# Moving ScalarE's other operations behind the fourth exponential of each group, in an attention and feed-forward kernel

## The chip, the cores and the metric

The kernel runs on one core of a Trainium2 chip, in one launch. The metric is the device time in microseconds: the median of three runs, 1362.31 us (1361.13 to 1363.66). The trace comes from one further execution under the profiler.

## What is computed

The reference is one post-norm transformer layer in fp32 on 16 sequences of 512 rows of 256:

```
q, k, v = split_heads(x @ Wq + bq), ... k, ... v        # 16 heads of 16
scores  = q k^T / sqrt(16) + slope[head] * (key - key.T) # the bias depends on the key's place
x1 = layernorm(x + softmax(scores) v @ Wo + bo)
probs = softmax(x1 @ Wr.T)                               # 8 experts; always the last one
y  = (gelu(x1 @ W1[7] + b1[7]) @ W2[7] + b2[7]) * probs[:, 7:8]
out = layernorm(x1 + y)
```

## The kernel before, in words

There are two stages: attention for all 16 batches, then the feed-forward part. The change lies in the first.

**Slots and steps.** Attention is written as slots, one for each batch, from -1 (FIRST, only preparation) to 15 (LAST). A slot has 64 steps (STEPS), and every engine walks through the same steps in its own program order. In slot s the softmax of batch s runs, the projections (q, k, v) of later batches, the maxima of batch s + 1, and the output projection of batch s - 2. has_a, has_e, has_w and has_o say which of these a slot has. What stands at which step is written by hand in tables at the top of the file (lines 41 to 81): it is these tables that the change edits.

**A step** makes one block of 128 keys by 512 queries for one head: TensorE writes scores into one of two banks ps_exp (line 609), ScalarE takes their exponential into probs (line 868). A step's product waits until the exponential two steps before has freed its bank (line 608). Four steps are a group: one block of keys for four heads. At the second step of the next group TensorE multiplies those four blocks by the values (line 619), four heads side by side in ps_pv, and after four groups the context of four heads stands there and ScalarE copies it out (keep_context, line 870), before the next value product may start.

**Maxima.** For a stable exponential the row maxima of each batch's scores are needed ahead of it. At every even step TensorE makes scores of the other orientation for two heads (scores_for_max, line 623; 32 of them, n = 0 to 31, a batch) into one of two double banks ps_max, and VectorE reduces them (row_max, line 1014). MAX_FROM is the step from which those of the next batch start. The maxima of eight heads are turned on TensorE ("nm", line 699), negated and split by ScalarE and VectorE into m_parts, and moved by SP into rows of qs, where the score products of step 0 (heads 0 to 7) and step 32 (heads 8 to 15) read them.

**The side bank.** One bank, ps_side, serves all the rest in turn, in the order of the table USES: "v" (values, two uses), "wo" (output projection, two), "nm" (two), "proj" (q and k for two halves of the heads, four); in the last slot "wr" and "yt" for the second stage. Each entry gives the step by which the fill is complete. "proj" and "v" are filled in two parts, four steps apart (fill_part, line 659), "wo" and "nm" in one (fill, line 678). ScalarE and VectorE read the bank behind it (the two functions named read), and the next use waits for that read.

**High and low halves.** Products are made with fp32r operands split in two, a rounded high half and the rest. ScalarE makes the high half of the next input (input_high, at HIGH_AT) and of the context (context_high, at CTX_HIGH_AT), VectorE the low half of the input (input_low, at LOW_AT), GpSimd (POOL in the profile) that of the context (context_low, line 1282), which TensorE's "wo" fill waits for.

**Queues.** All transfers are issued by SP, strictly in its program order (slot, line 489): keys and queries are saved to DRAM and loaded back in another layout (save, load), contexts and their sums moved (move), reciprocals stored and widened, maxima moved (maxima). A wait there holds everything behind it. GpSimd scales the context when inv_wide has landed, adds a bias to x_res, makes ct_lo and then the deviations of the layer norm (slot, line 1286).

**The steps that the change touches:** keep_context at steps 2, 18, 34 and 50; the "v" copies behind 7 and 15; input_high behind 15 and 23; "nm" 1 behind 23 and "nm" 0 behind 55; "proj" behind 35, 43, 51 and 63; context_high behind 54 and 58; "wo" fills at 19 and 27, read by VectorE. In the last slot the first products of the second stage stand at PRODUCTS_AT, and VectorE splits its weights at SPLIT_WEIGHTS_AT.

```python
if has_e(s):
    exponential(s, e, u)
    if u % 16 == 2 and u > 16:
        keep_context(s, s, u // 16 - 1)
if u == 2 and has_w(s):
    keep_context(s - 1, s, GROUPS - 1)
```

Of the kernel before, what the change touches and what calls it, by code (L numbers as in the profile page):

```python
# [5 lines left out]
F32 = mybir.dt.float32  # L6
F32R = mybir.dt.float32r
ALU = mybir.AluOpType
# [30 lines left out]


STEPS = 64
MAX_FROM = 20

USES = ((7, "v", 0), (15, "v", 1), (19, "wo", 0), (23, "nm", 1), (27, "wo", 1),
        (35, "proj", 0), (43, "proj", 1), (51, "proj", 2), (55, "nm", 0), (63, "proj", 3),
        (3, "wr", 0), (7, "yt", 0), (11, "yt", 1))

IN_PARTS = ("proj", "v")
PART = 4

HIGH_AT = {15: 0, 23: 1}
LOW_AT = {17: 0, 25: 1}

STATS_AT = {33: 0, 49: 1}
MOMENTS_AT = {41: 0, 57: 1}
NORM_AT = {1: 0, 9: 1}

INVERT_AT = 17
CTX_HIGH_AT = {54: 0, 58: 1}

KEPT = 2
MOVES = 5 * 16
# [9 lines left out]

PRODUCTS_AT = {31 + 8 * i + 4 * c: (i, c) for i in range(4) for c in range(CH)}
ASIDE = {(-1, 3): ("wo", 0, BATCH), (-1, 4): ("wo", 1, BATCH), (0, 4): ("wo", 0, BATCH + 1), (0, 5): ("wo", 1, BATCH + 1)}

READ_BEHIND = {(-1, 3): (-1, -1), (-1, 4): (-1, 2)}
SPLIT_WEIGHTS_AT = {18: 0, 24: 1, 37: 2, 41: 3}
SECOND_BEHIND = ((2,), (), (3,), (4,), (), (5,), (), (6, 7))  # L80
EPILOGUE_BEHIND = (3, 5, 7)

# [53 lines left out]
def layers(nc, io, y1, out, q_parts_dram, k_parts_dram, rows_dram, inv_dram):  # L136
    with ExitStack() as ctx:
# [240 lines left out]
        def _(sync):  # L378
# [68 lines left out]
            def move(b, g):  # L447

                sync.wait_ge(ctx_kept, b * GROUPS + g + 1)

                wait(sync, ct_low, b - 1)
                for j in range(4):
                    row = (4 * g + j) * HEAD_DIM % P
                    sync.dma_start(ctx_rows[row:row + HEAD_DIM, b % 2, g // 2, :],
                                   ctx_t[32 * j:32 * j + HEAD_DIM, g % KEPT, :]).then_inc(ctx_moved[g % KEPT], 16)
                sync.dma_start(sums[b % 2][32 * g:32 * g + 32, :],
                               ctx_t[HEAD_DIM:P:32, g % KEPT, :].rearrange("j (a n) -> j a n", n=SUMS)).then_inc(ctx_moved[g % KEPT], 16)
# [31 lines left out]
            def slot(s, e):  # L489
                more = within(s, 0, BATCH - 2)  # L490
                if has_a(s - 1):
                    save(s + 1, 1, 1)
                if has_w(s):
                    move(s - 1, GROUPS - 1)
                if more:

                    wait(sync, exp_full, s * STEPS)
                    load(s + 1, 1 - e, 1, which=(0,))
                if has_o(s - 1):
                    keep(s - 3)  # L500
                if has_w(s):
                    store_reciprocals(s - 1)
                if has_e(s):
                    move(s, 0)
                    maxima(s, e, 1)
                if has_a(s):
                    sync.wait_ge(xt_low, s * 2 + 6)
                    if s + 3 < BATCH:
                        sync.dma_start(xt[:], xt_view[s + 3]).then_inc(x_in, 16)
                if has_w(s):  # L510
                    if has_o(s):
                        sync.wait_ge(side_read, used(s, "wo", 1))
                    sync.dma_start(x_res[:], x_view[s - 1]).then_inc(xres_in, 16)
                    widen(s - 1)
                if more:
                    load(s + 1, 1 - e, 1, which=(1,))
                if s == BATCH - 2:
                    load_feed_forward()
                if has_e(s):
                    move(s, 1)  # L520
                if has_a(s):
                    save(s + 2, 0, 0)
                    save(s + 2, 0, 1)

                    wait(sync, exp_full, s * STEPS + STEPS // 2)
                    if s != FIRST:
                        load(s + 2, e, 0, which=(0,))
                if has_e(s):
                    move(s, 2)
                if has_a(s):  # L530
                    save(s + 2, 1, 0)
                if within(s, -1, BATCH - 2):
                    maxima(s, 1 - e, 0)
                if has_a(s):
                    load(s + 2, e, 0, which=(0, 1) if s == FIRST else (1,))
                if s == BATCH - 2:
                    load_first_rows()

# [50 lines left out]
        def _(pe):  # L589
# [69 lines left out]
            def fill_part(kind, i, s, part):  # L659

                if part == 0:
                    wait(pe, side_read, used(s, kind, i) - 1)
                if kind == "proj":
                    if part == 0:
                        pe.wait_ge(xt_low, s * 2 + 6)
                    k, f = i % 2, i // 2
                    at = slice(f * P, (f + 1) * P)
                    nc.tensor.matmul(ps_side[:], w_hi[:, k, part, at], xt_hi[:, part], start=part == 0, stop=False)  # L668
                    nc.tensor.matmul(ps_side[:], w_hi[:, k, part, at], xt_lo[:, part], start=False, stop=False)  # L669
                    last = nc.tensor.matmul(ps_side[:], w_lo[:, k, part, at], xt_hi[:, part], start=False, stop=part == CH - 1)  # L670
                if kind == "v":
                    t = slice((2 * i + part) * P, (2 * i + part + 1) * P)
                    last = three_products(ps_side[:, part * DIM:(part + 1) * DIM], [
                        (xt_hi[:, c, t], xt_lo[:, c, t], w_hi[:, 2, c], w_lo[:, 2, c]) for c in range(CH)])
                if part == 1:
                    last.then_inc(side_full, 1)

            def fill(kind, i, s):
# [12 lines left out]
                    for t in range(TILES):  # L691
                        last = nc.tensor.transpose(ps_side[:, t * P:(t + 1) * P], y_turn[0][:, t, i * P:(i + 1) * P], ident[:])
                if kind == "wo":
                    pe.wait_ge(ct_low, s - 1)
                    for h in range(2):
                        t = slice((2 * i + h) * P, (2 * i + h + 1) * P)
                        last = three_products(ps_side[:, h * DIM:(h + 1) * DIM], [
                            (ct_hi[:, c, t], ct_lo[:, c, t], w_hi[:, 3, c], w_lo[:, 3, c]) for c in range(CH)])
# [161 lines left out]
        def _(act):  # L860
# [12 lines left out]
                nc.scalar.activation(ctx_t[:, g % KEPT, :], ps_pv[:], ACT.Copy).then_inc(ctx_kept, 1)  # L873

            def context_high(i, w):
                if i == 0:
                    act.wait_ge(ctx_scaled, w + 1)

                    if w > 0:
                        act.wait_ge(side_full, used(w + 1, "wo", 1))  # L880
                nc.scalar.activation(ct_hi[:, i], ctx_rows[:, w % 2, i], ACT.Copy).then_inc(ct_high, 1)  # L881

            def input_high(i, b):
# [50 lines left out]
            def slot(s, e):  # L934
                for u in range(STEPS):
                    if has_e(s):
                        exponential(s, e, u)
                        if u % 16 == 2 and u > 16:
                            keep_context(s, s, u // 16 - 1)
                    if u == 2 and has_w(s):  # L940
                        keep_context(s - 1, s, GROUPS - 1)
                    for kind, i in uses_at(s, u):
                        if kind in ("proj", "v", "nm", "yt"):
                            read(kind, i, s, e)
                    if u in CTX_HIGH_AT and has_w(s):
                        context_high(CTX_HIGH_AT[u], s - 1)
                    if s == FIRST and u in SECOND_AT and SECOND_AT[u][1]:
                        second_projection(SECOND_AT[u][0])
                    if u in HIGH_AT and has_a(s):
                        input_high(HIGH_AT[u], s + 2)  # L950
# [305 lines left out]
        def _(pool):  # L1256
# [22 lines left out]
                pool.wait_ge(inv_landed, w * 32 + 32)  # L1279
                nc.gpsimd.tensor_tensor(ctx_rows[:, w % 2], ctx_rows[:, w % 2], inv_wide[:], ALU.mult).then_inc(ctx_scaled, 1)  # L1280

            def context_low(w):
                pool.wait_ge(ct_high, w * 2 + 2)
                nc.gpsimd.tensor_tensor(ct_lo[:], ctx_rows[:, w % 2], ct_hi[:].bitcast(F32), ALU.subtract).then_inc(ct_low, 1)  # L1284

            def slot(s, e):
                if has_w(s):
                    scale(s - 1)
                    add_bias(s - 1)
                    context_low(s - 1)  # L1290
                if has_o(s):
                    deviations(s - 2)

            slots(pool, slot)

            def f_slot(s, e, has_n, has_f):
                n = s + 1
                if has_n:
                    for i in range(0, HC, 2):

                        pool.wait_ge(h_high, count(n * HC + i + 1))
                        nc.gpsimd.tensor_tensor(h_lo[1 - e][:, i, :], act_out[:, i % 4, :], h_hi[1 - e][:, i, :].bitcast(F32),  # L1302
                                                ALU.subtract).then_inc(h_low[0], 1)
                        if isinstance(s, int) and s == 0 and i == 0:
                            context_low(BATCH - 1)
                if isinstance(s, int) and s < 1:
                    deviations(BATCH - 1 + s)
                if isinstance(s, int) and s < 0:
# [62 lines left out]
```

## Time and profile before

| | us |
|---|---|
| median of the runs | 1362.31 (1361.13 to 1363.66) |
| the profiled execution | 1359.38 |
| its span, first to last instruction | 1357.6 |
| a repeating attention slot | 55.39 |
| first exponential's product | 58.93 |
| end of slot 15 | 939.60 |

A window's row gives, for a stretch of the span, how long each engine was busy in it (with the count of its instructions), TensorE's granted clock as a share, and the share and rate of the transfers. Busy time of TensorE is modelled, since its products overlap: what a group of steps takes is better read from the starts of its score products (line 609) in the timeline. PE is TensorE's products, PEld its weight loads, DVE VectorE, ACT ScalarE, POOL GpSimd, SPq the queue of SP. A timeline row has start, duration, what ran, and in brackets the idle time of that engine before it with what ended it; x2 means that two in a row are merged. Slot 8 runs from 500.00 to 555.39, and slots 2 to 13 repeat it.

### The profile page before, as it was taken

What the parts mean: (1) busy time and instruction counts of PE and PEld (TensorE: products, weight loads), DVE (VectorE), ACT (ScalarE), POOL (GpSimd) and SP (SyncE); (2) the same over time, 40 slices, a digit from 0 to 9 for tenths busy, and PEclk for the clock granted to TensorE, in tenths of its full rate; (3) what the DMA queues carried; (4) which work ended last, traced back from release to release, by engine and by line L of the source; (5) the groups of instructions that cost most, each with busy time, mean ns of one, the idle gap of its engine ahead of it and who ended that gap; (6) DMA issues with size and microseconds to landing.
All of it is one profiled execution on the core that took longest, in us unless ns stands there. A gap on an engine that the chain in (4) does not pass through costs nothing.

```text
span 1357.6 us, 23142 instructions
## 1 busy us (share of the span) xinstructions
PE 1311.9 (97%) x8071; PEld 768.3 (57%) x8071; DVE 1037.5 (76%) x1539; ACT 837.4 (62%) x1491; POOL 240.1 (18%) x183
## 2 busy tenths in 40 slices
PE   4899999999999999999999999899999999999997
PEld 3434344443444444444444344344889999999997
DVE  5888888888888888888888888882865665665665
ACT  2278777777777777777777777776333333433331
POOL 0000202112011121120211202113522222222221
PEclk8699999999999999999999999999999999999999
DMA  6865768668677586676856867631231121121120
GB/s 194 149 133 106 165 120 170 127 126 171 137 153 154 129 162 137 135 157 138 160 135 122 170 127 156 135 118 47 64 109 47 46 93 46 46 93 46 47 92 31
DMA packets 119059, 159.29 MB, mean 117 GB/s; under 512 B 20488, under 2 KB 64920, under 8 KB 118936
## 3 DMA queue, kind: packets, MB, share of 16 engines
q1 hardware_dynamic: 118976, 158.22, 52.8%
q8 instruction: 48, 0.79, 0.3%
q14 instruction: 35, 0.29, 0.1%
HBM read 97.34 MB, written 50.99 MB: 109 GB/s over the span
## 4 chain that ended last, share of the span: by engine, by line
PE 90%; DVE 3%; ACT 3%; issue 1%; SPq 1%; DMA 1%; POOL 0%; POOLq 0%; DVEq 0%; ACTq 0%
PE ps_exp L609 20%; PE ps_pv L619 19%; PE ps_max L823 13%; PE ps_max L800 13%; PE ps_max L638 7%; PE ps_side L668 4%; PE ps_side L595 3%; PE ps_side L596 2%; PE ps_side L597 2%; PE ps_side L670 2%; PE ps_side L669 2%; ACT probs L868 1%; PE ps_pv L781 1%; DVE mx L1017 1%; PE ps_exp L766 1%
## 5 line engine op out<-in xcount | busy, mean ns | idle before, releaser
L868 ACT ACTIVATE probs<-ps_exp 128x512 f32<-128x512 f32 x1024 | 568.5, 598 | 205.0 <-PE ps_exp L609 200.3
L1017 DVE TENSOR_REDUCE mx<-ps_max 128x2 f32<-128x1024 f32 x512 | 616.6, 1217 | 84.9 <-PE ps_max L638 84.4
L609 PE MATMUL ps_exp<-qs,ks 52*128 52x512 f32 x1024 | 409.0, 462 | 13.7 <-ACT probs L868 11.7
L638 PE MATMUL ps_max<-ks,qs 50*128 50x512 f32 x1024 | 372.2, 456 | 11.1 <-DVE mx L1017 8.0
L609 PEld LDWEIGHTS ps_exp<-qs,ks 52*128 52x128 f32 x1024 | 163.5, 184 | 336.8 <-ACT probs L868 296.3
L619 PE MATMUL ps_pv<-probs,vals 128*32 128x512 f32 x2048 | 274.3, 608 | 1.2 <-ACT probs L868 1.2
L982 ACT ACTIVATE act_out<-ps_max,b 128x512 f32<-128x512 f32 x128 | 88.1, 691 | 174.4 <-PE ps_max L800 173.4
L823 PE MATMUL ps_max<-w,h_hi 128*128 128x256 f32 x1024 | 191.6, 286 | 0.1
L800 PE MATMUL ps_max<-xt_hi,w 128*128 128x512 f32 x512 | 182.2, 401 | 2.8 <-DVE xt_lo L1194 2.6
L823 PEld LDWEIGHTS ps_max<-w,h_hi 128*128 128x128 f32 x1024 | 161.1, 190 | 4.2 <-DVE ffn L1151 0.3
L638 PEld LDWEIGHTS ps_max<-ks,qs 50*128 50x128 f32 x1024 | 148.6, 189 | 20.1 <-DVE mx L1017 14.2
L1280 POOL TENSOR_TENSOR ctx_rows<-ctx_rows,inv_wide 128x1024 f32<-128x1024 f32 x16 | 38.2, 2386 | 646.0 <-DMA inv_wide<-inv_dram 646.0
L823 PE MATMUL ps_max<-w,h_lo 128*128 128x256 f32 x512 | 144.8, 283 | 0.0
L1211 DVE CAST h_hi<-act_out 128x512 fp32r<-128x512 f32 x128 | 57.1, 448 | 101.9 <-ACT act_out L982 101.3
L1302 POOL TENSOR_TENSOR h_lo<-act_out,h_hi 128x512 fp32r<-128x512 f32 x64 | 83.0, 1297 | 226.5 <-DVE h_hi L1211 226.5
L800 PEld LDWEIGHTS ps_max<-xt_hi,w 128*128 128x128 f32 x512 | 96.4, 188 | 22.8 <-issue 3.4
L800 PE MATMUL ps_max<-xt_lo,w 128*128 128x512 f32 x256 | 100.5, 393 | 0.0
L823 PEld LDWEIGHTS ps_max<-w,h_lo 128*128 128x128 f32 x512 | 97.2, 190 | 0.0
L619 PEld LDWEIGHTS ps_pv<-probs,vals 128*32 128x32 f32 x2048 | 40.3, 108 | 81.6 <-issue 79.4
L1284 POOL TENSOR_TENSOR ct_lo<-ctx_rows,ct_hi 128x1024 fp32r<-128x1024 f32 x16 | 38.1, 2380 | 146.6 <-ACT ct_hi L881 146.6
L668 PE MATMUL ps_side<-xt_hi,w_hi 128*128 128x512 f32 x112 | 56.3, 503 | 0.0
L982 ACT ACT_TABLE_LOAD x16 | 20.5, 1283 | 52.7 <-PE ps_max L800 52.7
(138 smaller groups left out, 1468.2 us busy)
## 6 DMA issues: line engine op xcount, KB each, us to landing
qs<-q_parts_dram SPq DMA_DIRECT2D x186, 128.0 KB, 4.2
ks<-k_parts_dram SPq DMA_DIRECT2D x186, 128.0 KB, 5.6
q_parts_dram<-q_parts SPq DMA_DIRECT2D x64, 256.0 KB, 3.5
k_parts_dram<-k_parts SPq DMA_DIRECT2D x64, 256.0 KB, 4.8
rows_to_turn<-attn_out SPq DMA_DIRECT2D x18, 512.0 KB, 4.6
xt<-in_inputs_turned SPq DMA_DIRECT2D x16, 512.0 KB, 3.8
ctx_rows<-ctx_t SPq DMA_DIRECT2D x256, 32.0 KB
x_res<-in_L_attn_inputs SPq DMA_DIRECT2D x16, 512.0 KB, 5.5
```

The costliest lines, as they stand in the source:

```text
L595: nc.tensor.matmul(out, l_hi, r_hi, start=i == 0, stop=False)
L609: nc.tensor.matmul(ps_exp[u % 2][:], ks[e][low:low + ROWS_EXP, c, kt * P:(kt + 1) * P], qs[e][low:low + ROWS_EXP, c, :], start=True, stop= ...
L619: last = nc.tensor.matmul(ps_pv[32 * j:32 * j + 32, :], vals[e][:, kt, 4 * g + j, :], probs[:, 4 * (tick % 2) + j, :], start=kt == 0, stop ...
L638: last = nc.tensor.matmul(ps_max[n % 2][:, odd, :], qs[e][low:low + ROWS_MAX, c, qt * P:(qt + 1) * P], ks[e][low:low + ROWS_MAX, c, :], st ...
L668: nc.tensor.matmul(ps_side[:], w_hi[:, k, part, at], xt_hi[:, part], start=part == 0, stop=False)
L800: last = nc.tensor.matmul(bank, l[:, c, i * P:(i + 1) * P], r[:, c, :], start=c == 0 and k == 0, stop=c == CH - 1 and k == 2)
L823: last = nc.tensor.matmul(ps_2[t % 2][:, t // 2, :], l[e][:, c, ts], r[:, c, :], start=c == 0 and l is h_hi and r is w2_hi, stop=c == HC - ...
L868: nc.scalar.activation(probs[:, u % 8, :], ps_exp[u % 2][:], ACT.Exp).then_inc(exp_done, 1)
L982: nc.scalar.activation(act_out[:, i % 4, :], bank, ACT.Gelu, bias=b1[:, i:i + 1]).then_inc(f1_act, 1)
L1017: nc.vector.tensor_reduce(mx[:, c // 4, qt, :].rearrange("p (o c) -> p o c", o=2)[:, :, c % 4:c % 4 + 1], ps_max[n % 2][:], AX_X, ALU.max) ...
L1211: nc.vector.tensor_copy(h_hi[1 - e][:, i, :], act_out[:, i % 4, :]).then_inc(h_high, 1)
L1302: nc.gpsimd.tensor_tensor(h_lo[1 - e][:, i, :], act_out[:, i % 4, :], h_hi[1 - e][:, i, :].bitcast(F32), ALU.subtract).then_inc(h_low[0], 1)
```

## The change

The tables get other steps, and the code around them follows:

- keep_context goes behind steps 3, 19, 35 and 51 (KEEP_AT).
- input_high goes to steps 19 and 27, input_low to 22 and 29.
- context_high's first half goes to step 59, its second to step 11 of the next slot; each waits for the scaled context and for the last "wo" fill. GpSimd's context_low is split in two halves to match, the second at the start of its next slot, the first behind the deviations; waits for ct_low count halves.
- In USES, "proj" 0 goes from 35 to 31, "wo" 1 from 27 to 35, "nm" 0 from 55 to 47, "proj" 2 from 51 to 55. The parts of a "proj" fill wait each for its own half of xt_lo.
- The maxima of the next batch start at step 14 instead of 20.
- On SP the second half of a load of keys goes ahead of the xt and x_res transfers, widen and save(s + 2, 0, 0) ahead of move(s, 1), x_res behind it; save(s + 2, 1, 0) goes to the end of a slot, the maxima for f = 0 ahead of move(s, 2).
- In the last slot the eight half products go to other steps, and the first two weight splits come earlier.

```diff
-MAX_FROM = 20
-
-USES = ((7, "v", 0), (15, "v", 1), (19, "wo", 0), (23, "nm", 1), (27, "wo", 1),
-        (35, "proj", 0), (43, "proj", 1), (51, "proj", 2), (55, "nm", 0), (63, "proj", 3),
+MAX_FROM = 14
+
+USES = ((7, "v", 0), (15, "v", 1), (19, "wo", 0), (23, "nm", 1), (31, "proj", 0),
+        (35, "wo", 1), (43, "proj", 1), (47, "nm", 0), (55, "proj", 2), (63, "proj", 3),
         (3, "wr", 0), (7, "yt", 0), (11, "yt", 1))
...
-HIGH_AT = {15: 0, 23: 1}
-LOW_AT = {17: 0, 25: 1}
+HIGH_AT = {19: 0, 27: 1}
+LOW_AT = {22: 0, 29: 1}
...
+KEEP_AT = 3
...
-CTX_HIGH_AT = {54: 0, 58: 1}
+CTX_HIGH_AT = (59, 11)
...
-PRODUCTS_AT = {31 + 8 * i + 4 * c: (i, c) for i in range(4) for c in range(CH)}
+PRODUCTS_AT = {u: (i // CH, i % CH) for i, u in enumerate((27, 31, 39, 43, 47, 51, 55, 59))}
...
-SPLIT_WEIGHTS_AT = {18: 0, 24: 1, 37: 2, 41: 3}
+SPLIT_WEIGHTS_AT = {13: 0, 16: 1, 37: 2, 41: 3}
...
-                wait(sync, ct_low, b - 1)
+                wait(sync, ct_low, 2 * (b - 1))
...
                 if has_e(s):
                     move(s, 0)
                     maxima(s, e, 1)
+                if more:
+                    load(s + 1, 1 - e, 1, which=(1,))
                 if has_a(s):
                     sync.wait_ge(xt_low, s * 2 + 6)
                     if s + 3 < BATCH:
                         sync.dma_start(xt[:], xt_view[s + 3]).then_inc(x_in, 16)
                 if has_w(s):
+                    widen(s - 1)
+                if has_a(s):
+                    save(s + 2, 0, 0)
+                if has_e(s):
+                    move(s, 1)
+                if s == BATCH - 2:
+                    load_feed_forward()
+                if has_w(s):
                     if has_o(s):
                         sync.wait_ge(side_read, used(s, "wo", 1))
                     sync.dma_start(x_res[:], x_view[s - 1]).then_inc(xres_in, 16)
-                    widen(s - 1)
-                if more:
-                    load(s + 1, 1 - e, 1, which=(1,))
-                if s == BATCH - 2:
-                    load_feed_forward()
-                if has_e(s):
-                    move(s, 1)
                 if has_a(s):
-                    save(s + 2, 0, 0)
                     save(s + 2, 0, 1)
 
                     wait(sync, exp_full, s * STEPS + STEPS // 2)
-                    if s != FIRST:
+                    if s == FIRST:
+                        save(s + 2, 1, 0)
+                    else:
                         load(s + 2, e, 0, which=(0,))
+                if within(s, -1, BATCH - 2):
+                    maxima(s, 1 - e, 0)
                 if has_e(s):
                     move(s, 2)
                 if has_a(s):
-                    save(s + 2, 1, 0)
-                if within(s, -1, BATCH - 2):
-                    maxima(s, 1 - e, 0)
-                if has_a(s):
                     load(s + 2, e, 0, which=(0, 1) if s == FIRST else (1,))
+                    if s != FIRST:
+                        save(s + 2, 1, 0)
...
-                    if part == 0:
-                        pe.wait_ge(xt_low, s * 2 + 6)
+                    pe.wait_ge(xt_low, s * 2 + 5 + part)
...
-                        if u % 16 == 2 and u > 16:
+                        if u % 16 == KEEP_AT and u > 16:
                             keep_context(s, s, u // 16 - 1)
-                    if u == 2 and has_w(s):
+                    if u == KEEP_AT and has_w(s):
                         keep_context(s - 1, s, GROUPS - 1)
...
-                    if u in CTX_HIGH_AT and has_w(s):
-                        context_high(CTX_HIGH_AT[u], s - 1)
+                    if u == CTX_HIGH_AT[1] and has_w(s - 1):
+                        context_high(1, s - 2)
+                    if u == CTX_HIGH_AT[0] and has_w(s):
+                        context_high(0, s - 1)
+                    if s == LAST and u == STEPS - 1:
+                        context_high(1, s - 1)
...
-            def context_low(w):
-                pool.wait_ge(ct_high, w * 2 + 2)
-                nc.gpsimd.tensor_tensor(ct_lo[:], ctx_rows[:, w % 2], ct_hi[:].bitcast(F32), ALU.subtract).then_inc(ct_low, 1)
+            def context_low(i, w):
+                pool.wait_ge(ct_high, w * 2 + i + 1)
+                nc.gpsimd.tensor_tensor(ct_lo[:, i], ctx_rows[:, w % 2, i], ct_hi[:, i].bitcast(F32), ALU.subtract).then_inc(ct_low, 1)
 
             def slot(s, e):
+                if has_w(s - 1):
+                    context_low(1, s - 2)
                 if has_w(s):
                     scale(s - 1)
                     add_bias(s - 1)
-                    context_low(s - 1)
                 if has_o(s):
                     deviations(s - 2)
+                if has_w(s):
+                    context_low(0, s - 1)
+                if s == LAST:
+                    context_low(1, s - 1)
```

## Rows read from the trace of the kernel before

**Rows 1.** Windows by slot (1, 8, 14, 15): us, busy of each engine, clock, transfers.

```profile
113.57:167.41 53.84, 52.88 (x313) 21.66 (x313) 43.81 (x42) 42.70 (x81) 7.12 (x3) 1.00 0.67 135
500.00:555.39 55.39, 55.09 (x337) 24.04 (x337) 47.79 (x56) 42.71 (x81) 8.34 (x6) 1.00 0.72 147
832.36:886.22 53.86, 49.07 (x313) 20.44 (x313) 44.66 (x51) 39.78 (x76) 8.02 (x6) 1.00 0.65 138
886.22:939.60 53.38, 50.27 (x275) 20.68 (x275) 26.02 (x36) 39.25 (x74) 8.66 (x6) 1.00 0.28 85
```

**Rows 2.** Waits in slot 8: who for whom, us in total, times, longest.

```profile
PEld ps_exp L609 <- ACT probs L868: 18.0, 30, 0.9
...
DVE mx L1017 <- PE ps_max L638: 5.5, 14, 0.8
```

**Rows 3.** Timeline of TensorE, slot 8: first score products of steps 4, 8 and 12.

```profile
503.23 0.49 PE L609 MATMUL ps_exp<-qs,ks 52*128 52x512 f32 x1
...
506.83 0.49 PE L609 MATMUL ps_exp<-qs,ks 52*128 52x512 f32 x1
...
510.04 0.50 PE L609 MATMUL ps_exp<-qs,ks 52*128 52x512 f32 x1
```

**Rows 4.** Timeline of ScalarE, slot 8: exponential of step 2, copies behind steps 2 and 7.

```profile
502.20 0.60 ACT L868 ACTIVATE probs<-ps_exp 128x512 f32<-128x512 f32 x1 [0.43 <-PE ps_exp L609]
502.69 0.60 ACT L873 ACTIVATE ctx_t<-ps_pv 128x512 f32<-128x512 f32 x1
...
506.94 0.60 ACT L925 ACTIVATE vals<-ps_side 128x512 f32<-128x512 f32 x1
```

**Rows 5.** Timeline of TensorE, slot 8: "wo" fill, step 20; steps 28 and 32.

```profile
515.96 0.38 PE L595 MATMUL ps_side<-w_hi,ct_hi 128*128 128x256 f32 x1
...
517.57 0.49 PE L609 MATMUL ps_exp<-qs,ks 52*128 52x512 f32 x1
...
524.83 0.50 PE L609 MATMUL ps_exp<-qs,ks 52*128 52x512 f32 x1
...
528.06 0.50 PE L609 MATMUL ps_exp<-qs,ks 52*128 52x512 f32 x1
```

**Rows 6.** Timeline of TensorE, slot 8: "nm" fill of step 55; steps 56 and 60.

```profile
547.25 0.60 PE L703 MATMUL ps_side<-ident,mx 128*8 128x128 f32 x4
547.78 0.50 PE L609 MATMUL ps_exp<-qs,ks 52*128 52x512 f32 x1
...
551.76 0.50 PE L609 MATMUL ps_exp<-qs,ks 52*128 52x512 f32 x1
```

**Rows 7.** Timeline of TensorE, slot 8: side product of step 47; step 48.

```profile
540.45 0.50 PE L668 MATMUL ps_side<-xt_hi,w_hi 128*128 128x512 f32 x1
541.35 0.50 PE L609 MATMUL ps_exp<-qs,ks 52*128 52x512 f32 x1
```

**Rows 8.** Timeline of VectorE, slot 8: reductions of step 28, of steps 44 and 46.

```profile
525.61 1.23 DVE L1017 TENSOR_REDUCE mx<-ps_max 128x2 f32<-128x1024 f32 x1
...
539.60 2.35 DVE L1017 TENSOR_REDUCE mx<-ps_max 128x2 f32<-128x1024 f32 x2
```

**Rows 9.** Timeline of SP, slot 8: move(8, 0) and the maxima's rows for step 32.

```profile
516.86 2.66 SPq L454 DMA_DIRECT2D ctx_rows<-ctx_t  x4
519.57 0.59 SPq L456 DMA_DIRECT2D sums<-ctx_t  x1
522.03 2.49 SPq L440 DMA_DIRECT2D qs<-m_parts  x4
```

**Rows 10.** Timelines of VectorE, SP and TensorE, slot -1 and start of slot 0.

```profile
27.14 0.69 DVE L1074 TENSOR_TENSOR xt_lo<-xt,xt_hi 128x512 fp32r<-128x512 f32 x1 [5.64 <-ACT xt_hi L889]
...
54.93 2.61 SPq L440 DMA_DIRECT2D qs<-m_parts  x4
...
58.93 0.50 PE L609 MATMUL ps_exp<-qs,ks 52*128 52x512 f32 x1 [1.22 <-DMA qs<-m_parts]
```

**Rows 11.** Timeline of GpSimd at 959.69; line 1158 on VectorE: ns min/median/max, first and last start.

```profile
959.69 2.39 POOL L1266 TENSOR_TENSOR x_res<-x_res,bo 128x1024 f32<-128x1024 f32 x1
...
L1158 DVE SCALAR_TENSOR_TENSOR f_out<-ffn,gate,residual_rows x64: 483/485/2115, 960.2 to 1350.1; 128x256 f32<-128x256 f32 x64
```

More of the change, by code:

```diff
@@ L693, in fill @@
                 if kind == "wo":
-                    pe.wait_ge(ct_low, s - 1)
+                    pe.wait_ge(ct_low, 2 * (s - 1))
                     for h in range(2):
@@ L875, in context_high @@
             def context_high(i, w):
[L876 to L880, printed above, removed]
+                act.wait_ge(ctx_scaled, w + 1)
+                if w > 0:
+                    act.wait_ge(side_full, used(w + 1, "wo", 1))
                 nc.scalar.activation(ct_hi[:, i], ctx_rows[:, w % 2, i], ACT.Copy).then_inc(ct_high, 1)
@@ L1304, in f_slot @@
                         if isinstance(s, int) and s == 0 and i == 0:
-                            context_low(BATCH - 1)
+                            context_low(0, BATCH - 1)
+                            context_low(1, BATCH - 1)
                 if isinstance(s, int) and s < 1:
```

## The prediction

> **What bounds the kernel now.** I read the windows by slot first (a slot is one pass of 64 steps, 55.39 us where it repeats). In such a slot TensorE counts 55.09 of 55.39 us busy, VectorE 47.79, ScalarE 42.71, at the full granted clock [rows 1]. So TensorE bounds the attention stage, but its busy time hides waits: the table of waits has its weight load held 18.0 us in one slot by ScalarE's exponentials, mostly behind products still running [rows 2]. How much of that is lost shows only in the timeline, by the time from one group of four steps to the next.
>
> A group with a value copy behind its fourth exponential runs from 506.83 to 510.04, 3.21 us; the one with a context copy behind its third runs from 503.23 to 506.83, 3.60 [rows 3]. ScalarE takes operations 0.49 us apart, exponential at 502.20, copy at 502.69 [rows 4]. Behind the third exponential the copy makes the fourth late, and two steps on TensorE wants the bank that it frees. Behind the fourth, the side product of that step gives ScalarE time, and the copy at 506.94 costs nothing. So about 3.2 is the floor, and each operation in the wrong place costs 0.39. Worst is the group that has ct_hi behind its third and the maxima's copy behind its fourth exponential, and the next one, with the second ct_hi close behind: 547.78 to 551.76, 3.98, 0.77 over the floor [rows 6].
>
> **The floor of a slot.** A group with a part of a value's fill takes 3.21 [rows 3], one with a part of a projection 3.23 (524.83 to 528.06) [rows 5]; 16 of 3.22 are 51.5. From the fill's start to the next exponential's product an ordinary fourth step takes 0.90 (540.45 to 541.35) [rows 7], a "wo" step 1.61 (515.96 to 517.57) [rows 5], so 0.7 more, twice, and an "nm" step 0.53 (547.25 to 547.78) [rows 6], so 0.37 less, twice. Sum 51.5 + 1.4 - 0.74 = 52.2. So 55.39 - 52.2 = 3.2 us of a slot are waits on ScalarE, the most that the rearranging can remove there.
>
> **The change, part by part.** No product, copy or transfer is added to the attention stage but POOL's ct_lo, now two halves.
>
> ScalarE's moves. keep_context goes from steps 2, 18, 34, 50 to 3, 19, 35, 51; the xt_hi copies from 15 and 23, where they shared a group, to 19 and 27; ct_hi from 54, 58 to 59 and step 11 of the next slot. At 19 two operations share a group, but the "wo" fill, 0.7 longer, covers the second. Gain 3.2.
>
> Less what comes new:
> - *keep_context at 3 and 51.* The next value product waits for it. A copy ends 0.49 + 0.60 behind the start of the fourth exponential [rows 4]. Bounds 0 (the value copy in the same place) and 0.39 (the copy in the old one) each; nearer to the first, 0.05 each, 0.1. At 19 and 35 the "wo" fill covers it.
> - *nm0 at 47, maxima from 14.* Its fill needs maximum 15, reduced at step 44, two steps behind the read of proj 1 (step 43 before and after). Before, the reduction that stands there starts at 539.60 [rows 8]; with half of the 2.35 that two take it ends by 540.8. A fill at 47 starts at 540.45 [rows 7]. So TensorE waits about 0.4, once a slot. Queued behind it is everything of TensorE; VectorE's next maximum is late by as much, and its bank is wanted only four steps on.
> - *proj 0 from 27 to 31, input_low at 29.* The low half is now behind the reduction of step 28. That starts at 525.61 [rows 8], half of 2.35 for it, then 0.69 for the low half [rows 10]: 527.5. The fill's second part starts 0.90 ahead of the group's end [rows 7], 528.06 [rows 5], at 527.16: 0.3, once a slot.
> - *short "nm" groups.* An ordinary group hides its copy just so; one shorter by 0.37 hides less of it. For nm1 at 23, between 0 and 0.37, I take 0.25; at 47 the wait of 0.4 covers it.
> - *VectorE.* The two reductions and the reads of each group fit: 47.79 us of work [rows 1], and of the idle 7.6 only 5.5 are for maxima [rows 2], so 2.1 for ScalarE's half of a read: 49.9 in a slot of 53.3. Cost 0; were this cover gone, each late reduction would hold a maximum's product, up to 1.2.
> - *SP.* A slot's transfers keep their number. Key loads move ahead of the xt, x_res and inv_wide transfers, since maxima start six steps earlier; inv_wide comes later, but only ct_hi at 59 wants what scale makes of it. maxima(f=1) follow nm1's read as before: 522.03 to 524.52 [rows 9], and from the start of the kernel landing is about 1.4 behind the last issue (54.93 + 2.61 to 58.93) [rows 10]. That is 525.9 against 528.06, where step 32 wants them [rows 5]. The stretch 23 to 32 loses the "wo" fill and its waits, some 0.9, and the read comes 0.4 later, so of 2.1 some 0.8 are left. Cost 0.
> - *POOL.* A half of ct_lo at step 11 is due at 19, scale and add_bias stay in the middle, deviations now go ahead of ct_lo. Cost 0, for nothing of it is wanted within 3 us.
>
> Per slot: -3.2 + 0.1 + 0.4 + 0.3 + 0.25 = -2.1 (rounded). Twelve equal slots, 2 to 13: -25.2.
>
> The others: slot 1 has no "wo" to hide the pair at 19, which costs two times 0.49 less the slack, about 0.7: -1.4 of its 53.84. Slot 0 has neither "wo" nor ct_hi to win on: 0. Slot 14 (53.86) has four keeps at 0.39 and about 1.1 on ct_hi, less 0.3 in each of three groups without a side product: -1.8. Slot 15 (53.38) likewise, with both ct_hi in crowded groups: -2.0 [rows 1].
>
> Slot -1, ahead of the first exponential. VectorE paces it. Before, it idled 5.64 us up to 27.14 for the high half of xt [rows 10]; now five maxima stand ahead of that wait. But three more maxima, 1.2 each, must go ahead of the first exponential, and on SP the maxima's rows stand behind a save that needs second_projection 2, at step 52 still. The first exponential's product, at 58.93 [rows 10], moves between -2 and +4; I take +2, for the wait that it had (1.22) was on those rows.
>
> Sum: -25.2 - 1.4 - 1.8 - 2.0 + 2.0 = -28.4. The profiled execution took 1359.38: 1331.0. It lies 2.9 under the median of the runs, 1362.31, so 1334. The FFN stage keeps its time.
>
> **A row that speaks against the change.** While POOL's add of 959.69 runs for 2.39, VectorE's first f_out of 960.2, which reads two operands in SBUF, takes 2.12; the median of 64 such is 0.49 [rows 11]. In the attention stage VectorE's input_low reads two SBUF operands, and both it and POOL's halves move. But scale waits for inv_wide, which SP sends only behind the xt transfer that waits for both input_low, and the half at step 11 is over by about 15: they can't meet, and I count 0.
> The Trainium skill, "SBUF — State Buffer", section "SBUF: two separate sides", calls the port pair of VectorE and GpSimd an exclusive lock, held for a whole instruction. The row agrees; by that rule a meeting would cost VectorE up to a whole POOL instruction, and it is one way to the second rival's time.
>
> **Rivals.**
> - *The new waits don't appear* (nm0 and proj 0 meet finished work, the start gains): 14 slots of 0.7 to 1.0 and 2 to 4 at the start, 12 to 18 us better, about 1320. Against it: both waits follow from rows that don't move. Chance 0.14.
> - *VectorE becomes the bound.* With 49.9 of 53.3 spoken for, one late operation a slot (a meeting with POOL, or nm0's wait passed on) may not be won back: 1 us in 12 slots, about 1346. For it: idle time ahead of VectorE's maxima is only 5.5 a slot now [rows 2]. Chance 0.14.
> - *Slower: the maxima's rows land late at step 32.* SP is one queue, and ahead of them stands move(s, 0), five issues from 516.86, 3.25 us [rows 9], whose copy goes to step 19. If it made them 4 us later than I take, 3.2 beyond the 0.8 left would be lost in 14 slots: +45 - 28 = +17, 1379. It decides from 0.8 + 31/14, some 3 us late. Against it: from step 19 to nm1's read are four steps and more, and five issues fit into these. Chance 0.06.
> - *It does not do what it says.* TensorE's waits only change places, since products per slot are the same: 1362. Against it: groups at 3.21 exist. Chance 0.04.
>
> **How the numbers follow.** The forecast has 0.62. The range 1320 to 1347 takes in the first two rivals and the bounds of the start. Under or over 0.2% (2.7 us, about what this kernel's measurement tells from no change): faster 0.90, same 0.04, slower 0.06.
>
> **What would show it.** Right: slots of about 53.3; groups with keep_context and ct_hi at 3.2 to 3.3; a wait on the maxima of 0.4 at the nm fill of step 47, one on xt_lo of 0.3 at step 31; first exponential near 61. Wrong: groups still at 3.6; VectorE with no idle time ahead of its maxima; a wait of TensorE for qs<-m_parts in every slot.

## The result, and the profile after

The changed kernel takes **1331.16 us** (median of 4 runs, 1330.76 to 1331.49) against 1361.81 of the kernel before (median of 4 runs): a ratio of 0.977 (95% interval 0.976 to 0.979). The forecast was 1334.0, in a range of 1320 to 1347.

Windows of the changed kernel, slots 1, 8, 14 and 15 and what follows them, with the columns of [rows 1]:

```profile
115.32:167.26 51.94, 50.35 (x314) 20.61 (x314) 43.78 (x42) 42.25 (x80) 6.04 (x3) 1.00 0.67 145
487.79:541.30 53.51, 52.81 (x337) 23.01 (x336) 47.63 (x56) 42.83 (x81) 8.57 (x6) 1.00 0.72 153
808.25:859.85 51.60, 47.84 (x313) 20.29 (x313) 44.62 (x51) 39.41 (x76) 8.58 (x6) 1.00 0.67 165
859.85:910.58 50.73, 49.32 (x269) 20.86 (x269) 24.88 (x37) 38.95 (x75) 8.56 (x6) 1.00 0.24 72
910.58:1329.10 418.52, 406.56 (x2712) 373.08 (x2712) 266.21 (x667) 150.83 (x210) 115.66 (x105) 0.99 0.19 63
```

Counts of instructions and the busy times of VectorE and ScalarE in slot 8 stand as before; TensorE counts 2.3 us less busy time for as many products. So no work went away, only waits inside TensorE's modelled busy time. The whole 28.5 us between the two spans (1357.6 to 1329.1) is accounted for:

| | before | after | difference | forecast |
|---|---|---|---|---|
| first exponential's product at | 58.93 | 59.86 | +0.93 | +2.0 |
| slot 0 | 54.64 | 55.47 | +0.83 | 0 |
| slot 1 | 53.84 | 51.93 | -1.91 | -1.4 |
| slots 2 to 13 | 664.95 | 640.99 | -23.96 | -25.2 |
| slot 14 | 53.86 | 51.60 | -2.26 | -1.8 |
| slot 15 | 53.38 | 50.73 | -2.65 | -2.0 |
| the second stage | 418.00 | 418.52 | +0.52 | 0 |
| sum | | | -28.5 | -28.4 |

Where it came from shows in the starts of score products in slot 8, steps 4, 8 and 12, as in [rows 3]:

```profile
491.02 0.50 PE L616 MATMUL ps_exp<-qs,ks 52*128 52x512 f32 x1
...
494.24 0.50 PE L616 MATMUL ps_exp<-qs,ks 52*128 52x512 f32 x1
...
497.48 0.49 PE L616 MATMUL ps_exp<-qs,ks 52*128 52x512 f32 x1
```

The group from step 4 took 3.60 us and takes 3.22; the next keeps its 3.2. ScalarE's timeline has the reason, against [rows 4]:

```profile
489.98 1.08 ACT L874 ACTIVATE probs<-ps_exp 128x512 f32<-128x512 f32 x2 [0.43 <-PE ps_exp L616]
490.95 0.61 ACT L879 ACTIVATE ctx_t<-ps_pv 128x512 f32<-128x512 f32 x1
491.62 1.08 ACT L874 ACTIVATE probs<-ps_exp 128x512 f32<-128x512 f32 x2
```

Third and fourth exponential now run together, the context copy behind them, and the next exponential starts on its product. The two new waits of the forecast are there, on TensorE at steps 31 and 47:

```profile
513.62 0.50 PE L674 MATMUL ps_side<-xt_hi,w_hi 128*128 128x512 f32 x1 [0.25 <-DVE xt_lo L1083]
...
527.85 0.60 PE L709 MATMUL ps_side<-ident,mx 128*8 128x128 f32 x4 [0.46 <-DVE mx L1026]
```

The waits of slot 8, against [rows 2]: who for whom, us in total, times, longest.

```profile
PEld ps_exp L616 <- ACT probs L874: 15.5, 23, 0.8
...
DVE mx L1026 <- PE ps_max L645: 3.5, 10, 0.5
```

ScalarE holds TensorE's score products 23 times instead of 30, and VectorE, whose work did not grow but whose slot is shorter, has 3.5 us of its maxima waits left instead of 5.5.

### The profile page after: what moved, and what is told of

Same layout as the page of the kernel before. It is cut to its first block, busy times and chain, and to the rows that moved or that the text cites. A ratio compares the mean times of both kernels' runs of the same rounds, so it can differ in the third digit from the quotient of the medians.

```text
span 1329.1 us, 23172 instructions
## 1 busy us (share of the span) xinstructions
PE 1278.9 (96%) x8071; PEld 753.7 (57%) x8071; DVE 1036.5 (78%) x1539; ACT 838.6 (63%) x1491; POOL 244.5 (18%) x199
## 4 chain that ended last, share of the span: by engine, by line
PE 83%; DVE 13%; ACT 2%; DMA 1%; issue 1%; SPq 1%; POOL 0%; POOLq 0%; DVEq 0%; ACTq 0%
PE ps_exp L616 16%; PE ps_pv L626 16%; PE ps_max L806 13%; PE ps_max L829 13%; DVE mx L1026 7%; PE ps_max L645 6%; PE ps_side L602 4%; PE ps_side L674 3%; PE ps_side L603 2%; PE ps_side L604 2%; PE ps_side L676 2%; PE ps_side L675 2%; DVE xt_lo L1083 1%; PE ps_pv L787 1%; PE ps_exp L772 1%; PE ps_side L709 1%
## 5 line engine op out<-in xcount | busy, mean ns | idle before, releaser
L874 ACT ACTIVATE probs<-ps_exp 128x512 f32<-128x512 f32 x1024 | 555.0, 594 | 163.5 <-PE ps_exp L616 160.7
L616 PE MATMUL ps_exp<-qs,ks 52*128 52x512 f32 x1024 | 384.7, 453 | 6.3 <-ACT probs L874 5.9
L616 PEld LDWEIGHTS ps_exp<-qs,ks 52*128 52x128 f32 x1024 | 158.9, 185 | 297.8 <-ACT probs L874 263.4
L1293 POOL TENSOR_TENSOR ct_lo<-ctx_rows,ct_hi 128x512 fp32r<-128x512 f32 x32 | 41.5, 1299 | 174.7 <-ACT ct_hi L886 174.7
```

What stands on the lines that cost most here:

```text
L616: nc.tensor.matmul(ps_exp[u % 2][:], ks[e][low:low + ROWS_EXP, c, kt * P:(kt + 1) * P], qs[e][low:low + ROWS_EXP, c, :], start=True, stop= ...
L874: nc.scalar.activation(probs[:, u % 8, :], ps_exp[u % 2][:], ACT.Exp).then_inc(exp_done, 1)
```

## The experiments

Each kernel is the changed one with the edit shown, timed against the kernel before on the same chip. Three chips were used, and the medians of the kernel before on them lie between 1361.97 and 1363.24 us. Differences to the changed kernel are between medians of separate series of runs, so a difference of a few us is read from the steps of the trace and not from the medians alone.

**1. The context copy back behind the third exponential.**

```diff
-KEEP_AT = 3
+KEEP_AT = 2
```

> The changed kernel with keep_context back behind the third exponential (steps 2, 18, 34, 50), all else as changed. My theory: a copy behind the third exponential costs 0.39 us only where the fourth step has no longer fill to cover it. At 18 and 34 the wo fill of steps 19 and 35 covers it, so steps 2 and 50 alone pay: 0.78 in each of some 14 slots, with a little more in slots 0 and 1 that have no wo: 10 to 14 us slower than the changed kernel (about 1342 to 1345), groups of steps 4 and 52 later by 0.39, those of 20 and 36 unmoved. Rival A, every copy costs its 0.39 wherever it stands: four a slot, 20 to 23 us slower. Rival B, the transfers' order and the maxima brought the gain and the copies' places nothing: within 2 us.

Measured 1343.41 us (1343.14 to 1345.59), ratio 0.985 (0.980 to 0.990): 12.2 over the changed kernel, inside the theory's numbers and far from both rivals. In the timeline of this kernel ScalarE and TensorE at steps 2 to 5 of slot 8 read:

```profile
497.50 0.60 ACT L874 ACTIVATE probs<-ps_exp 128x512 f32<-128x512 f32 x1 [0.42 <-PE ps_exp L616]
498.00 0.59 ACT L879 ACTIVATE ctx_t<-ps_pv 128x512 f32<-128x512 f32 x1
498.48 1.78 ACT L874 ACTIVATE probs<-ps_exp 128x512 f32<-128x512 f32 x3
```

```profile
498.52 0.50 PE L616 MATMUL ps_exp<-qs,ks 52*128 52x512 f32 x1
...
499.13 0.49 PE L616 MATMUL ps_exp<-qs,ks 52*128 52x512 f32 x1
...
500.55 0.50 PE L616 MATMUL ps_exp<-qs,ks 52*128 52x512 f32 x1
```

Exponential, copy and exponential start 0.5 apart; TensorE's step 4 takes 0.61 instead of 0.34 and step 5 1.42 instead of 1.32. That is 0.37 a group, and 0.36 at steps 52 and 53. At steps 20 and 36, behind the "wo" fills, step 4's price is absent (0.34): a longer side product covers the copy even in the wrong place. Of the 12.4 us between the two spans, 10.6 stand in slots 1 to 14 (8.2 in slots 2 to 13, 1.6 in slot 1, which has no "wo", 0.8 in slot 14). The other 1.8 come ahead of slot 1 and are not all the copies': the first exponential's product is 0.79 later already, where the edit moves nothing.

**2. The other operations as well.** ct_hi and the second xt_hi copy one step earlier:

```diff
-HIGH_AT = {19: 0, 27: 1}
+HIGH_AT = {19: 0, 26: 1}
-KEEP_AT = 3
+KEEP_AT = 2
-CTX_HIGH_AT = (59, 11)
+CTX_HIGH_AT = (58, 10)
```

> As the run with keep_context back behind the third exponential, and ct_hi at 58 and 10 and the second xt_hi at 26 as well: three more copies a slot moved one step ahead, from the fourth to the third exponential of their group, none with a wo fill behind it. My theory: three more times 0.39 in 12 to 14 slots, 13 to 16 us slower than that run, 24 to 30 slower than the changed kernel, which is nearly all of its gain over the kernel before. Rival B, places of copies don't matter: within 2 us of the changed kernel. If the cost doesn't add up (one late exponential makes up for the next), clearly under 20.

Measured 1356.20 (1354.73 to 1357.37), ratio 0.994 (0.991 to 0.996): 12.8 over experiment 1, a little under the 13 to 16 expected, 25.0 over the changed kernel. Slot 8 takes 55.04 us; steps 4, 12, 28, 52 and 60 take 0.59 to 0.64 instead of 0.34, and the wait at step 31 goes. That xt_hi is earlier is not the reason: VectorE's low half still starts directly behind the reduction of step 28, 25.8 us into the slot, where the changed kernel has 25.1:

```profile
521.98 3.55 DVE L1026 TENSOR_REDUCE mx<-ps_max 128x2 f32<-128x1024 f32 x3
525.45 0.68 DVE L1083 TENSOR_TENSOR xt_lo<-xt,xt_hi 128x512 fp32r<-128x512 f32 x1
```

But step 31 starts at 26.28 instead of 25.19, because steps 28 and 29 are 0.39 longer and the fill comes that much later. So 0.30 of the price at step 28 is paid back at once, in each of slots 2 to 13; three times 0.39 less 0.30 is 0.87 a slot, and 0.83 was measured there. The place of these operations, with nothing else undone, is worth 25 of the 30.7 us, after that repayment.

**3. The second low half earlier.**

```diff
-LOW_AT = {22: 0, 29: 1}
+LOW_AT = {22: 0, 27: 1}
```

> The changed kernel with VectorE's second input_low one reduction earlier (step 27 instead of 29, so ahead of the reduction of step 28). My theory: the second part of proj 0 at step 31 waits 0.30 us a slot for this low half (1.53 against 1.23), because it stands behind a reduction; ahead of it the wait goes: 14 slots of 0.30, 4 us faster than the changed kernel (about 1327), step 31 back at 1.23. Rival: the reduction of step 28, now 0.5 us later, hands the wait on to a product of the maxima, and the time stays within 1 us.

Measured 1325.11 (1324.55 to 1326.38), ratio 0.971 (0.967 to 0.975): 6.0 better than the changed kernel, more than the 4 expected. Step 31 is back at 1.23 us from 1.53, which is 0.3 in each of 14 slots, 4.2. The rest is outside that wait: the span is 6.3 shorter, 1.2 of it in the second stage (417.3 against 418.5). That isn't the edit's: experiments 5 and 8 have 417.4 there with other edits. The changed kernel's execution has a granted clock of 0.50 from 912.5 to 915.9, at the start of that stage, and the executions of experiments 3 and 8 have 1.00 in the same place, so a us of the second stage is scatter between executions. Some 0.5 more stand ahead of slot 1, where executions differ by that much and more (experiment 1).

**4 and 5. The start of the maxima, from both sides.**

```diff
-MAX_FROM = 14
+MAX_FROM = 12
```

> The changed kernel with the next batch's maxima from step 12 instead of 14, so that maximum 15 is reduced ahead of the read of proj 1 at step 43. My theory: the nm fill of step 47 now starts without its wait (the step takes 1.38, 0.53 over the 0.85 of the nm fill at 23), but the group then is as short as that of step 23 and pays 0.23 for its copy: 0.3 gained in each of 14 slots, less about 1.2 for one more maximum ahead of the first exponential: 2 to 4 us faster than the changed kernel. Rival: the fill waits for the side bank (the read of proj 1) and not for the maximum: no gain, about 1 us slower.

Measured 1328.23 (1327.75 to 1330.25), ratio 0.974 (0.970 to 0.978), 2.9 better than the changed kernel. Step 47 takes 0.86 instead of 1.38, and steps 48 and 49 take 0.47 and 1.43 instead of 0.34 and 1.32: of the 0.52 saved, 0.24 come back, as the forecast said of a short "nm" group.

```diff
-MAX_FROM = 14
+MAX_FROM = 16
```

> The changed kernel with the next batch's maxima from step 16 instead of 14: the opposite dose to the run from step 12. My theory, the nm fill of step 47 waits for the reduction of maximum 15, now that of step 46, which stands one reduction (1.14 us) further behind the read of proj 1: 14 slots of 1.0 to 1.15 more, 12 to 15 us slower than the changed kernel (about 1345), the step of 47 at about 2.5, with perhaps 1 us won back before the first exponential. Rival, the start of the maxima only shifts work: within 3 us.

Measured 1349.28 (1348.33 to 1352.06), ratio 0.990 (0.987 to 0.993): 18.1 worse than the changed kernel, more than expected. The row of the nm product in slot 8 of this kernel:

```profile
538.78 0.60 PE L709 MATMUL ps_side<-ident,mx 128*8 128x128 f32 x4 [1.59 <-DVE mx L1026]
```

Step 47 takes 2.52 us as expected, 1.14 more, and slots 2 to 13 are about 1.1 longer each; the rest is at the start (first product at 60.82 instead of 59.86, slot 0 1.07 longer), in slot 1 (1.17) and in slot 14 (2.65, with a stretch of 3.4 us at a granted clock of 0.50 in it). Two steps later cost 1.1 us a slot, nearly a whole reduction, and two steps earlier gain 0.28: the change stands close to the edge.

**6. The old order of SP's queue.** All else as changed.

```diff
-                if more:
-                    load(s + 1, 1 - e, 1, which=(1,))
...
-                    widen(s - 1)
-                if has_a(s):
-                    save(s + 2, 0, 0)
-                if has_e(s):
-                    move(s, 1)
...
                     sync.dma_start(x_res[:], x_view[s - 1]).then_inc(xres_in, 16)
+                    widen(s - 1)
+                if more:
+                    load(s + 1, 1 - e, 1, which=(1,))
...
+                if has_e(s):
+                    move(s, 1)
                 if has_a(s):
+                    save(s + 2, 0, 0)
```

The save, the move and the maxima of the slot's end stand in their old order too.

> The changed kernel with SP's transfers in the old order within a slot (the key load for heads 8 to 15 behind the xt, x_res and inv_wide transfers, a save ahead of the maxima's rows); the steps of all engines as changed. My theory: the rearranging of the queue earns nothing by itself but is a condition: in the old order the key load is issued only behind x_res, which waits for the read of wo 1 (now step 35), and lands about 2 to 3 us after step 46 wants it for maximum 16; TensorE waits there in every slot: 25 to 45 us slower than the changed kernel. Rival: the loads have slack as before and the order is worth nothing: within 3 us of the changed kernel.

Measured 1487.11 (1483.35 to 1495.91), ratio 1.091 (1.086 to 1.097): 156 over the changed kernel, more than three times what was expected. SP's timeline, slot 8 (557.13 to 621.94), and TensorE's at step 46:

```profile
588.96 0.38 SPq L516 DMA_DIRECT2D x_res<-in_L_attn_inputs  x1
589.44 1.29 SPq L473 DMA_DIRECT2D inv_wide<-inv_dram  x2
590.78 2.80 SPq L432 DMA_DIRECT2D ks<-k_parts_dram  x6
```

```profile
604.61 0.80 PE L641 MATMUL ps_max<-ks,qs 50*128 50x512 f32 x2 [8.11 <-DMA ks<-k_parts_dram]
605.21 0.62 PE L612 MATMUL ps_exp<-qs,ks 52*128 52x512 f32 x1
```

The x_res transfer waits until the "wo" fill of step 35 has been read, and the keys of heads 8 to 15 stand behind it. They are issued 33.6 us into the slot; step 46 wants them at 38.9 for maximum 16, and gets them at 47.5. (In the kernel before, the same order issued them at 527.48, 27.5 into slot 8, and maximum 16 stood at step 52.) The windows of the wait and of what follows it:

```profile
602.99:605.00 2.01, 0.39 (x2) 0.39 (x3) 0.00 (x0) 0.00 (x0) 2.01 (x1) 0.50 0.53 147
605.00:612.21 7.21, 7.21 (x26) 2.49 (x24) 4.92 (x6) 3.85 (x7) 0.23 (x1) 0.52 0.85 143
612.21:621.94 9.73, 9.73 (x59) 3.76 (x59) 7.62 (x9) 7.55 (x14) 2.52 (x3) 1.00 0.31 95
```

After 8 idle us TensorE works at a granted clock of 0.52, near 1.2 GHz, for 7 us, and only then at full speed. Steps 47 to 51 take 7.04 us instead of 4.62, among them step 49 with 2.42 instead of 1.32. Step 46 is 8.87 longer and these five 2.42, and that is the whole of what slot 8 lost (64.80 against 53.51).

**7. Both gains together.** MAX_FROM = 12 and LOW_AT = {22: 0, 27: 1}.

> The changed kernel with maxima from step 12 and the second input_low at step 27 together. My theory: the two waits (xt_lo at step 31, maximum 15 at step 47) stand in different groups and don't share cover, so the gains add: 6.0 from the one and 2.9 from the other, about 1322 us, slots of about 52.8. Rival: VectorE is now near its bound (50 of 52.8 us), one wait comes back elsewhere, and the time is that of the earlier input_low alone, 1325.

Measured **1322.26** (1320.66 to 1324.39), ratio 0.970 (0.966 to 0.973): 8.9 better than the changed kernel, the sum of 6.0 and 2.9, and the best of all. Its slot takes 52.76 us; over slots 2 to 13 a slot is on average 0.64 shorter than in the changed kernel, and experiments 3 and 4 had gained 0.34 and 0.29. In its profile slot 15 takes 53.80 against 50.81 in experiment 3, with a stretch of 8 us at a granted clock of 0.57 and no wait ahead of it of the size seen in experiment 6; why is open.

**8 and 9. Which part of the queue's order it was.** Experiment 6 with the load of keys alone put back ahead:

```diff
                     maxima(s, e, 1)
+                if more:
+                    load(s + 1, 1 - e, 1, which=(1,))
```

> The old order of SP's queue in the changed kernel, but with the key load of heads 8 to 15 ahead of the xt, x_res and inv_wide transfers as in the changed kernel. Theory: the 156 us of the old order were the key load (TensorE waited 115.6 us for ks in 15 slots, and worked at half clock behind each wait), so about 150 of them go. What stays is the order at the slot's end: the rows of maxima for step 0 stand behind a save that waits for the query part read at step 55, about 48.9 us into the slot; save 1.1, rows 2.5 and 1.4 to land make 53.9 against a slot of 53.4, so 0.5 to 1 us of 14 slots is waited for qs<-m_parts: 1337 to 1347, and slots of 53.9 to 54.5. Rival: the key load is all, and the rows of maxima meet their step: 1330 to 1334, slots of 53.4. Second rival: order and keys are not separable, the time stays over 1400.

Measured 1330.84 (1329.85 to 1330.92), ratio 0.978 (0.976 to 0.979): the time of the changed kernel. The theory falls and its first rival holds. The moves of save, maxima, x_res and widen bring nothing that can be measured; the key load is all. The theory had the save at 48.9 us into the slot; SP's timeline, slot 8 from 487.62, has it at 47.9 and the rows issued by 51.5:

```profile
535.50 1.08 SPq L419 DMA_DIRECT2D q_parts_dram<-q_parts  x2
536.63 2.51 SPq L443 DMA_DIRECT2D qs<-m_parts  x4
```

Then the changed kernel with that load alone put back, behind xt and inv_wide but still ahead of x_res:

```diff
                     maxima(s, e, 1)
-                if more:
-                    load(s + 1, 1 - e, 1, which=(1,))
...
                     widen(s - 1)
+                if more:
+                    load(s + 1, 1 - e, 1, which=(1,))
```

> The changed kernel with only the key load of heads 8 to 15 put back behind the xt and inv_wide transfers (x_res stays behind it). Theory: in the old order what made the keys late is the wait of x_res for the wo fill of step 35 (issue at 33.7 us into the slot, landing at 47). Without that wait ahead of it the load is issued at about 29 to 32 us into the slot and lands some 4 to 8 later, 36 to 40, against step 46 at 38.9, which wants it: 0 to 1 us in each of 14 slots, 1331 to 1345, and no stretch at half clock. Rival: the two transfers of half a megabyte ahead of it make it late by themselves, as in the old order: slots of 58 and over, 1400 or more.

Measured 1402.99 (1393.42 to 1410.78), ratio 1.028 (1.022 to 1.034): 72 over the changed kernel, and the theory falls here as well. SP issues the keys early enough, in slot 8 from 535.21, and TensorE still waits:

```profile
561.00 0.39 SPq L512 DMA_DIRECT2D xt<-in_inputs_turned  x1
561.49 1.29 SPq L473 DMA_DIRECT2D inv_wide<-inv_dram  x2
562.82 2.80 SPq L432 DMA_DIRECT2D ks<-k_parts_dram  x6
```

```profile
578.11 0.54 PE L645 MATMUL ps_max<-ks,qs 50*128 50x512 f32 x2 [3.56 <-DMA ks<-k_parts_dram]
```

From the last issue (565.62) to the product is 12.5 us. Step 46 waits 4.06 us more than it should, and behind it the windows show the half clock again:

```profile
574.30:578.40 4.10, 0.54 (x3) 0.29 (x3) 0.81 (x1) 0.60 (x1) 0.00 (x0) 1.00 1.08 189
578.40:584.60 6.20, 6.20 (x24) 2.05 (x23) 4.08 (x6) 3.08 (x6) 2.37 (x1) 0.50 0.95 204
```

So it isn't the "wo" wait alone. A megabyte (one transfer of 512 KB and two of 256 KB in the table of transfers) ahead of the keys on the same queue is enough; with the "wo" wait and x_res ahead of them as well it was 156.

The same trace holds a counter-test. In slot 13 (from 834.39) there is no next xt to transfer, and inv_wide alone stands ahead of the keys:

```profile
860.16 1.29 SPq L473 DMA_DIRECT2D inv_wide<-inv_dram  x2
861.49 2.81 SPq L432 DMA_DIRECT2D ks<-k_parts_dram  x6
```

They are issued 27.1 us into the slot, hardly earlier than the 27.6 of slot 8, yet step 46 takes its ordinary 0.34 and the slot 53.38, as in the changed kernel (53.43). So neither the time of issue nor inv_wide made the keys late: the 512 KB of xt together with it did.

## Why the prediction was right

**The main term held.** 3.2 us a slot for ScalarE's operations behind the fourth exponential, less what comes new, 2.1 forecast and 24.0 / 12 = 2.0 measured. Experiments 1 and 2 show the cause: putting these operations behind a third exponential again, where five of them a slot have nothing to cover them, costs 25 us with nothing else undone. The two runs do not rebuild the old crowding behind step 55, with ct_hi and the maxima's copy in one group. That this is part of the 3.2 is read from the steps (56 and 57 took 2.42 together and take 1.66) and was not tested by itself.

- *keep_context at 3 and 51:* forecast 0.1, measured 0 (steps 4 and 5 take 0.34 and 1.32, as in groups without a copy).
- *nm0 at 47:* forecast 0.4, measured 0.52 by the step (1.38 against 0.86 in experiment 4), 0.46 by the row. As forecast, this wait covers what the short group would cost: without it 0.24 comes back (experiment 4). *nm1 at 23:* forecast 0.25; steps 24 and 25 take 0.47 and 1.42, together 0.23 over the ordinary.
- *proj 0 at 31:* forecast 0.3, measured 0.30, and experiment 3 takes it away.
- *The pair at 19* is covered by the "wo" fill, as said. In slot 1, without that fill, it costs 0.47 (steps 20 to 22 take 0.49, 1.49 and 0.49 instead of an ordinary 0.34, 1.32 and 0.34) where I had 0.7. The gains of slots 1, 14 and 15 were sized too small, by 0.5, 0.5 and 0.65.
- *VectorE.* It was as full as I had it. It counts 47.63 after and idles 5.88 of 53.51, of which 3.5 are for maxima; the other 2.4 are mostly the waits for ScalarE's half of a read, which I had put at 2.1. That makes 50.0 spoken for, where I had 49.9. The conclusion, that VectorE does not become the bound, held. It has little room in one place: the nm product of step 47 follows its last reduction directly.
- *GpSimd and VectorE* did not meet in the attention stage: the 32 low halves of the input take 677 to 693 ns, the median 681. So there was no whole instruction to be paid for.
- *SP: "Cost 0".* Right as a sum, but I gave the deciding move half a clause. The load of keys ahead of xt and inv_wide is a condition of the earlier maxima and "wo" 1 at step 35: without it 72 to 156 us are lost, more than the change brings. The rest of the new order is indeed worth 0 (experiment 8).

**The start was over-sized.** Forecast +2.0 by the first exponential's product and 0 for slot 0, measured +0.93 and +0.83. The wait for the maxima's rows, 1.22 in [rows 10], is down to 0.30:

```profile
59.86 0.76 PE L616 MATMUL ps_exp<-qs,ks 52*128 52x512 f32 x1 [0.30 <-DMA qs<-m_parts]
```

Of the three additional reductions, some 3.6 us of VectorE's, only 0.93 reached this product: its maxima start at 25.14, where it idled up to 27.14 before. That slot 0 is 0.83 longer I had not foreseen. Its first eight steps take 10.05 us instead of 8.61, with TensorE longer at half clock (the granted clock from 65 to 75 us is 0.78, before 0.95); the rest of the slot gains 0.6. Neither of the two numbers is sharp. In experiment 1, whose edit moves nothing ahead of the first exponential, its product comes at 60.65 and slot 0 takes 56.51 instead of 55.47; its granted clock from 52.3 to 59.1 is 0.50, where the changed kernel has 1.00.

**Where the 2.8 us between 1334.0 and 1331.16 come from.** The sum for the profiled execution was 1331.0 and that execution took 1330.95. That they agree to 0.1 is luck: against the forecast, slots 2 to 13 came out 1.2 slower, slot 0 and the second stage together 1.4 slower, the start 1.1 faster and slots 1, 14 and 15 together 1.6 faster, and these misses cancel. What the 2.8 us come from is "it lies 2.9 under the median of the runs", added on top: the profiled execution of the changed kernel lies 0.2 under its median. One such distance is scatter and says nothing of the next kernel.

The rivals: the new waits appear, so the first falls; the second would have had slots of over 54. In slot 8 the maxima's rows were issued by 512.00 and wanted at 514.51, 2.5 us later, and no product there waited for them; with the 1.4 us of the forecast for landing that leaves 1.1, where I had 0.8.

## What to carry to other kernels

Where an engine shows as nearly always busy, read the distance between starts of the same instruction instead: here 0.39 us a group were lost without an idle time, and came back by moving one operation behind its neighbour. When work is moved earlier, move the transfers that feed it ahead of the large ones on the same queue, not only ahead of the queue's waits; missing that cost up to five times what the change brings. The waits that a forecast sizes are a list of next edits: taking both away gave 8.9 us more.

## What I had not expected of the hardware

Here a stall of some us cost more than its length. After TensorE stood for 4.1 us in experiment 9, it worked for 6.2 us at a granted clock of 0.50, and in experiment 6, after 8.1 us, for 7.2 us at 0.52; the changed kernel has 1.00 over slot 8. The five steps behind the stall (47 to 51) took 2.4 to 2.5 us more in both. And the time that a transfer took to land went with what was queued ahead of it. The rows of the key load in the table of transfers, of the changed kernel (from 511 to 530 us) and of experiment 9 (560 to 580), with KB of each and the median us from issue to landing:

```profile
ks<-k_parts_dram SPq DMA_DIRECT2D x6, 128.0 KB, 4.2
```

```profile
ks<-k_parts_dram SPq DMA_DIRECT2D x6, 128.0 KB, 8.7
```

With xt and inv_wide in front the median doubles, and the product that needs all six started 12.5 us behind the last issue. With inv_wide alone in front, in slot 13 of experiment 9 (858 to 880), the median is 5.1:

```profile
ks<-k_parts_dram SPq DMA_DIRECT2D x6, 128.0 KB, 5.1
```

Whether the larger transfers were served first or all shared the time was not tried.
